# Attention and experts: turning P and the normalised O by one DMA, and projecting in three f16 products

**Trace summary.** How to read it: one execution, slowest core, us unless ns; L and a number is a source line. 1 busy time by engine, 2 the same in 40 slices (tenths; PEclk the granted TensorE clock), 3 DMA queues, 4 the chain that set the end, 5 groups by cost and what they waited for, 6 DMA issues and landing times. The chain is left out here.

```text
span 1127.3 us, 46562 instructions
## 1 busy us (share of the span) xinstructions
PE 1066.8 (95%) x13640; PEld 868.2 (77%) x13640; DVE 888.7 (79%) x3847; ACT 810.8 (72%) x2407; POOL 683.3 (61%) x1155
## 2 busy tenths in 40 slices
PE   4999999999999999999999999998499999999995
PEld 3888888888888888888888888886256666666664
DVE  4898898898988988989989889887765656565553
ACT  4777778777877787787778777875366666667562
POOL 5566566565665665655656656654047767767673
PEclk9999999999999999999999999999589999999998
DMA  3765555555555555555555555555001121111112
GB/s 102 121 106 109 109 100 114 105 106 111 106 103 114 100 109 107 101 114 106 105 112 105 104 113 100 111 102 86 0 11 29 29 58 37 37 56 29 50 54 66
DMA packets 307337, 96.83 MB, mean 86 GB/s; under 512 B 284256, under 2 KB 300640, under 8 KB 307296
## 3 DMA queue, kind: packets, MB, share of 16 engines
q1 hardware_dynamic: 306432, 94.16, 41.7%
q10 hardware_dynamic: 864, 2.16, 0.5%
HBM read 16.58 MB, written 4.19 MB: 18 GB/s over the span
## 5 line engine op out<-in xcount | busy, mean ns | idle before, releaser
L408 ACT ACTIVATE probs<-neg,negmax 128x120 f32<-128x120 f32 x1024 | 320.3, 383 | 157.7 <-DVE negmax L430 157.6
L430 DVE CUSTOM_DVE_ANT_0 neg<-bk_s,bias_sb 128x120 f32<-128x120 f32 x1024 | 227.5, 277 | 77.3 <-PE bk_s L550 73.7
L270 POOL CAST p_parts<-probs 128x480 f16<-128x480 f32 x256 | 150.2, 587 | 135.6 <-ACT probs L408 131.8
L1098 POOL TENSOR_TENSOR hid<-hid_f,hid 128x512 f16<-128x512 f32 x128 | 167.7, 1314 | 73.9 <-ACT hid L1052 72.9
L550 PE MATMUL bk_s<-qk 64*128 64x120 f32 x2048 | 181.4, 296 | 0.5 <-DVE negmax L430 0.5
L498 DVE TENSOR_TENSOR p_parts<-probs,p_parts 128x480 f16<-128x480 f32 x256 | 177.6, 694 | 0.7 <-POOL p_parts L270 0.5
L550 PEld LDWEIGHTS bk_s<-qk 64*128 64x128 f32 x2048 | 134.2, 186 | 45.4 <-issue 45.3
L589 PE MATMUL bk_y<-wp_sb,oT 128*128 128x128 f32 x1024 | 156.3, 275 | 0.0
L1152 DVE TENSOR_TENSOR hid_f<-bk_u,silu 128x512 f32<-128x512 f32 x128 | 88.3, 690 | 85.3 <-ACT silu L1045 35.0
L378 ACT COPY qk<-bk_a 128x496 f32<-128x496 f32 x256 | 144.7, 565 | 3.3 <-PE bk_a L537 3.3
L589 PEld LDWEIGHTS bk_y<-wp_sb,oT 128*128 128x128 f32 x1024 | 134.5, 191 | 0.2 <-ACT oT L371 0.2
(11 more groups left out here) (161 smaller groups left out, 3399.9 us busy)
## 6 DMA issues: line engine op xcount, KB each, us to landing
y_all<-y SPq DMA_DIRECT2D x128, 64.0 KB, 2.0
wst<-ffn_w SPq DMA_DIRECT2D x64, 96.0 KB, 2.3
x_sb<-x SPq DMA_DIRECT2D x64, 64.0 KB, 2.0
pT<-p_parts SPq DMA_TRANSPOSE x256, 3.1
out<-x_sb SPq DMA_DIRECT2D x16, 256.0 KB, 2.0
ctx_f<-ctx_t SPq DMA_DIRECT2D x64, 60.0 KB, 1.9
w_f<-wqkv_t ACTq DMA_DIRECT2D x3, 512.0 KB, 5.4
wp_sb<-wp_t ACTq DMA_DIRECT2D x1, 512.0 KB, 6.2
```

What stands on the lines that cost most here:

```text
L270: pool.tensor_copy(p_parts[g][:, 0, :, 0:K], probs[g % 2][:, :, :]).then_inc(p_hi_ready, 1)
L408: e = nc.scalar.activation(probs[g % 2][:, i, :], neg[g % 2][:, i, :], ACT.Exp, bias=negmax[g % 2][:, i:i + 1], scale=-1.0)
L430: r = nc.vector.tensor_tensor_reduce(out=neg[g % 2][:, i, :], in0=bk_s[i % 2][:, (i // 2) * K:(i // 2 + 1) * K], in1=bias_sb[:, :], scale= ...
L1098: nc.gpsimd.tensor_tensor(hid[1][par][:, ic, :], hid_f[ic % 2][:, :], hid[0][par][:, ic, :], ALU.subtract).then_inc(hid_lo_ready, 1)
```

**Starting point.**

| | before |
|---|---|
| median of 3 runs | 1128.38 us (1127.79 to 1129.33) |
| the profiled execution | 1129.07 us, span 1127.3 us |
| busy share of the span | TensorE 95%, weight load 77%, VectorE 79%, ScalarE 72%, GpSimd 61% |
| from one load of x to the next (a batch of four groups) | 407.76 to 419.63 us |
| DMA queue of data | 94.16 MB, 41.7% of 16 engines' time |
| one turn of P, from issue to landing | 3.1 us |

**Reference program.**

```python
x = x + xattn(layernorm(x), ctx, ctx, bias, Wq, Wk, Wv, Wp)   # x [64,128,128], ctx [64,120,128], 16 heads of 64
x = x + ffn(layernorm(x), gate_w, w_gate, w_up, w_down)

def xattn(queries, keys, values, attn_bias, Wq, Wk, Wv, Wp):
    q, k, v = split_heads(queries @ Wq.T), split_heads(keys @ Wk.T), split_heads(values @ Wv.T)
    scores = einsum('bhqd,bhkd->bhqk', q, k) * 128 ** -0.5 + attn_bias
    out = einsum('bhqk,bhkd->bhqd', softmax(scores), v)
    return merge_heads(out) @ Wp.T

def ffn(x, ...):   # 8 experts; each takes the top 32 of the 128 tokens of a batch
    affinity = softmax(x @ gate_w.T);  gating, idx = top_k(affinity over tokens, 32)
    x_e = (silu(x[idx] @ w_gate.T) * (x[idx] @ w_up.T)) @ w_down.T
    return zeros.at[idx].add(gating * x_e)
```

**Modification.** O after its normalisation is split by ScalarE (upper part) and GpSimd (lower part) into four more blocks of the buffer that holds the parts of P. One DMA then turns twelve blocks of 128x128 f16 (384 KB) in place of eight: P of the newest group and O of the group four steps older. TensorE's two turns of O, ScalarE's copy of them and one PSUM bank go; the bank becomes a second one for V. The projection uses f16 parts of Wp in three products for each pair of heads, two steps later than before. The turned blocks lie in the memory of the loaded weights. On TensorE, V is made right behind the scores; on VectorE the lower part of P comes last in a step; on GpSimd the upper part of a slot's last group moves from the start of the next slot to the end of its own.

```diff
-TURN_LAG = PV_LAG + 1
-PROJ_LAG = PV_LAG + 2
+SPLIT_LAG = PV_LAG + 1
+PROJ_LAG = PV_LAG + 4
...
+        BLOCKS = 2 * GH + 2 * GP
+        parts = [sb(f"parts{i}", [S, BLOCKS, 128], F16) for i in range(GROUPS)]
...
-        bk_a, bk_b, bk_o, bk_x, bk_y, bk_m = (bank(n) for n in ("bk_a", "bk_b", "bk_o", "bk_x", "bk_y", "bk_m"))
+        bk_b = [bank("bk_b0"), bank("bk_b1")]
+        bk_a, bk_o, bk_y, bk_m = (bank(n) for n in ("bk_a", "bk_o", "bk_y", "bk_m"))
...
# SyncE
+                if live(b5):
+                    sp.wait_ge(o_lo_ready, 4 * b5 + g5 + 1)
+                    alone(sp)
+                    if some(4 * b5 + g5 - GROUPS + 1):
+                        sp.wait_ge(proj_written, 4 * b5 + g5 - GROUPS + 1)
+                    alone(sp)
+                sp.dma_start_transpose(turned[g][:, blocks, :], parts[g][:, blocks, :].rearrange("p a b -> p (a b)")
+                                       ).then_inc(moved[g], 16)
...
# GpSimd
-                pool.memset(p_parts[i][:, :, :, K:], 0.0).then_inc(const_ready, 1)
+                pool.memset(parts[i][:, :, :], 0.0).then_inc(const_ready, 1)
...
+            def lower_o(t, g):
+
+                b5, g5 = behind(t, g, SPLIT_LAG)
+                if live(b5):
+                    n = 4 * b5 + g5
+                    pool.wait_ge(o_hi_ready, n + 1)
+                    pool.tensor_tensor(o_parts[g5][:, 1, :, :], o_sb[g5 % 2][:, :, :], o_parts[g5][:, 0, :, :],
+                                       ALU.subtract).then_inc(o_lo_ready, 1)
...
-                upper_parts(t - 1, GROUPS - 1)
+                lower_o(t, 0)
...
                 upper_parts(t, 0)
+                lower_o(t, 1)
...
+                upper_parts(t, 3)
...
# ScalarE
-                    nc.scalar.copy(oT[g4 % 2][:, :, :].rearrange("p a b -> p (a b)"),
-                                   bk_x[:, 0:GP * S]).then_inc(oT_ready, 1)
...
+                    act.wait_ge(o_ready, 4 * b5 + g5 + 1)
+                    if some(b5 + 1):
+                        act.wait_ge(moved[g5], 16 * (b5 + 1))
+                    alone(act)
+                    nc.scalar.copy(o_parts[g5][:, 0, :, :], o_sb[g5 % 2][:, :, :]).then_inc(o_hi_ready, 1)
...
# TensorE
+                    if some(4 * t + g - 1):
+                        pe.wait_ge(v_lo_ready, 4 * t + g - 1)
+                    c = 2 * HD + GH * DH * g
+                    product(bk_b[g % 2][0:K, 0:GH * DH], cT, (w_hi[:, c:c + GH * DH], w_lo[:, c:c + GH * DH])
+                            ).then_inc(v_written, 1)
...
+                    pe.wait_ge(moved[g4], 16 * (b4 + 2))
...
+                        nc.tensor.matmul(bk_y[:, 0:D], oh, wp_hi[:, at, :], start=(g4 == 0 and j == 0), stop=False)
+                        nc.tensor.matmul(bk_y[:, 0:D], oh, wp_lo[:, at, :], start=False, stop=False)
+                        m = nc.tensor.matmul(bk_y[:, 0:D], ol, wp_hi[:, at, :], start=False,
+                                             stop=(g4 == GROUPS - 1 and j == GP - 1))
...
-                        m = nc.tensor.transpose(bk_x[:, j * S:(j + 1) * S],
-                                                o_sb[g3 % 2][:, 2 * j:2 * j + 2, :].rearrange("p a b -> p (a b)"),
-                                                ident[:, :])
...
-                        m = nc.tensor.matmul(bk_y[:, 0:D], oT[g4 % 2][:, j, :], wp_sb[:, GP * g4 + j, :],
-                                             start=(g4 == 0 and j == 0), stop=(g4 == GROUPS - 1 and j == GP - 1))
...
# VectorE: the order of a step
+  neg; statistics; xn; x1; 1/sum; lower part of V; O; xn2; lower part of P
```

More of the change, by code:

```diff
@@ L17 @@
 PV_LAG = 4
-TURN_LAG = PV_LAG + 1
-PROJ_LAG = PV_LAG + 2
+SPLIT_LAG = PV_LAG + 1
+PROJ_LAG = PV_LAG + 4
+X1_GROUP = (PROJ_LAG + 3) % 4
 def cross_attention_moe_kernel(nc, x, ctx_t, bias, wqkv_t, wp_t, gate_t, ffn_w, out):
@@ L96, in attention @@
         wp_sb = sb("wp_sb", [2 * DH, PAIRS, D], F32)
+        wp_hi = sb("wp_hi", [2 * DH, PAIRS, D], F16)
+        wp_lo = sb("wp_lo", [2 * DH, PAIRS, D], F16)
         bias_sb = sb("bias_sb", [S, K], F32)
@@ L119, in attention @@
         probs = two("probs", [S, GH, K], F32)
-        p_parts = [sb(f"p_parts{i}", [S, 2, GH, 128], F16) for i in range(GROUPS)]
-        pT = [sb(f"pT{i}", [128, 2 * GH, S], F16) for i in range(GROUPS)]
+        BLOCKS = 2 * GH + 2 * GP
+        parts = [sb(f"parts{i}", [S, BLOCKS, 128], F16) for i in range(GROUPS)]
+        p_parts = [parts[i][:, 0:2 * GH, :].rearrange("p (a b) c -> p a b c", a=2) for i in range(GROUPS)]
+        w_f = sb("w_f", [D, 3 * HD], F32)
+        assert 3 * HD == GROUPS * BLOCKS * S // 2
+        turned = [w_f[:, i * BLOCKS * S // 2:(i + 1) * BLOCKS * S // 2].bitcast(F16).rearrange("p (a b) -> p a b", a=BLOCKS)
+                  for i in range(GROUPS)]
+        pT = [turned[i][:, 0:2 * GH, :] for i in range(GROUPS)]
+        oT = [turned[i][:, 2 * GH:, :] for i in range(GROUPS)]
+        o_sb = two("o_sb", [S, GH, DH], F32)
         rsum = sb("rsum", [S, GH], F32)
-        o_sb = two("o_sb", [S, GH, DH], F32)
-        oT = two("oT", [2 * DH, GP, S], F32)
-        w_f = sb("w_f", [D, 3 * HD], F32)
+        o_parts = [parts[i][:, 2 * GH:, :].rearrange("p (a b) (c d) -> p a (b c) d", a=2, c=2) for i in range(GROUPS)]
         bk_s = [bank("bk_s0"), bank("bk_s1")]
-        bk_a, bk_b, bk_o, bk_x, bk_y, bk_m = (bank(n) for n in ("bk_a", "bk_b", "bk_o", "bk_x", "bk_y", "bk_m"))
+        bk_b = [bank("bk_b0"), bank("bk_b1")]
+        bk_a, bk_o, bk_y, bk_m = (bank(n) for n in ("bk_a", "bk_o", "bk_y", "bk_m"))
         xn_turned, x2_turned, gate_out = bk_m[:, 0:128].bitcast(F16), bk_m[:, 128:256], bk_m[:, 256:256 + E]
@@ L132, in attention @@
         loaded_b, loaded_xc, loaded_ffn = sem("loaded_b"), sem("loaded_xc"), sem("loaded_ffn")
-        weight_parts = ((loaded_wq, slice(0, HD)), (loaded_wk, slice(HD, 2 * HD)), (loaded_wv, slice(2 * HD, 3 * HD)))
+        weight_parts = ((loaded_wv, slice(2 * HD, 3 * HD)), (loaded_wq, slice(0, HD)), (loaded_wk, slice(HD, 2 * HD)))
         const_ready = sem("const_ready")
@@ L150, in attention @@
         p_hi_ready, p_lo_ready = sem("p_hi_ready"), sem("p_lo_ready")
-        pT_moved = [sem(f"pT_moved{i}") for i in range(GROUPS)]
+        moved = [sem(f"moved{i}") for i in range(GROUPS)]
         pv_written, o_ready = sem("pv_written"), sem("o_ready")
-        oT_written, oT_ready = sem("oT_written"), sem("oT_ready")
+        o_hi_ready, o_lo_ready = sem("o_hi_ready"), sem("o_lo_ready")
+        wp_hi_ready, wp_ready = sem("wp_hi_ready"), sem("wp_ready")
         proj_written, x1_ready = sem("proj_written"), sem("x1_ready")
@@ L219, in turn @@
                 n = 4 * (t - 1) + g
[L220 to L226, removed]
-            def slot(t, par):
[L229 to L239, removed]
+                b5, g5 = behind(t, g, PV_LAG)
+                blocks = slice(0 if live(t - 1) else 2 * GH, BLOCKS)
+                if not live(t - 1) and not live(b5):
+                    return
+                if live(t - 1):
+                    sp.wait_ge(p_lo_ready, n + 1)
+                    alone(sp)
+                    if some(n - GROUPS + 1):
+                        sp.wait_ge(pv_written, n - GROUPS + 1)
+                    alone(sp)
+                if live(b5):
+                    sp.wait_ge(o_lo_ready, 4 * b5 + g5 + 1)
+                    alone(sp)
+                    if some(4 * b5 + g5 - GROUPS + 1):
+                        sp.wait_ge(proj_written, 4 * b5 + g5 - GROUPS + 1)
+                    alone(sp)
+                sp.dma_start_transpose(turned[g][:, blocks, :], parts[g][:, blocks, :].rearrange("p a b -> p (a b)")
+                                       ).then_inc(moved[g], 16)
+            def slot(t, par):
+                for g in range(GROUPS):
+                    turn(t, g)
+                    if g == 0 and live(t + 2):
+                        load_x(t + 2, par)
+                    if g == 1 and live(t + 1):
+                        load_ffn(t + 1, (par + 1) % 2)
             load_x(0, 0)
-            slots(sp, slot, end=B + 1, loop_end=loop_end - 2)
+            slots(sp, slot, end=B + 3, loop_end=loop_end - 2)
         @block.gpsimd
@@ L267, in upper_parts @@
                     if some(t - 1):
-                        pool.wait_ge(pT_moved[g], 16 * (t - 1))
+                        pool.wait_ge(moved[g], 16 * (t - 1))
                     alone(pool)
                     pool.tensor_copy(p_parts[g][:, 0, :, 0:K], probs[g % 2][:, :, :]).then_inc(p_hi_ready, 1)
+            def lower_o(t, g):
[5 more added lines that the diff above has]
+                                       ALU.subtract).then_inc(o_lo_ready, 1)
             def slot(t, par):
@@ L315, in slot @@
                 upper_parts(t, 1)
+                lower_o(t, 2)
                 if live(t):
@@ L326, in slot @@
                 upper_parts(t, 2)
+                lower_o(t, 3)
                 if live(t):
@@ L364, in step @@
```

(124 more changed lines are left out.)

**Estimate beforehand.** TensorE bounded attention's 2.97 us groups; after the change VectorE's 2.65 us was the floor, with 2.83 us taken. 36 us gained over 256 groups, less about 5 us at start and end, gave 1097 us, range 1064 to 1140 us.

**After the run.** New time over old: 0.963, so faster.

The changed kernel takes 1087.03 us (1084.95 to 1088.91) against 1128.24 us for the kernel before, now the median of four runs: the ratio is 0.963, with a 95% interval of 0.962 to 0.964, so 41 us are gained.

The account below looks back on a forecast made before the run.

Parts of the forecast that it names:

- TensorE's term: Attention on TensorE: six f16 products, about 0.30 us, replace 0.70 us of f32 turns and projection, leaving about 2.57 us a group.
- The limits behind TensorE: Attention, per group: VectorE keeps 2.65 us, GpSimd rises to 2.3 to 2.7 us, and GpSimd's work slows VectorE.
- The 0.86 us that the prediction took for this split: VectorE's split of P in the kernel before: 0.86 us beside GpSimd, cited as a sign that GpSimd slows VectorE.
- the forecast of 0.41 to 0.88 us: GpSimd in attention: the added 128x256 subtraction costs 0.41 to 0.88 us more a group.
- The prediction's way to a slower kernel: Attention: turns outgrowing their bytes, or GpSimd above 3 us, hold groups at 3.05 us, giving 1154 us; slower had chance 0.20.
- the DMA is not yet a limit: DMA queue in attention: a 384 KB turn takes 1.86 us by size, under a group's time; P has over two steps.
- 5 us lost at the ends: Start and end: longer clearing of buffers and two more steps of lag cost about 5 us.
- The steady term: Attention's 256 groups: each falls from 2.97 to 2.83 us, 0.14 x 256 = 36 us gained.
- VectorE's floor of 2.65 us: Attention: VectorE keeps all its operations, so a group takes at least 2.65 us, a gain of at most 82 us.

**Why the prediction was right, and what it left out.**

**The main cause.** The change gains 41 us (1128.24 to 1087.03 us) because TensorE's work for a group of heads became 0.37 us shorter (0.33 us of f16 products in place of 0.70 us), and because V's second bank and its new place in the order let the kernel use that time. In these runs neither gained without the other. With eight more f16 products for each group put back on TensorE, the changed kernel took 1146.26 us. With V put back to one bank and to its old places on TensorE, ScalarE and VectorE, it took 1132.95 us. Either loss is the whole gain. One limit of the second run: the projection kept its new place ahead of P times V and so stood right behind the scores, as it does in neither kernel; V's old place with the projection's old place was not run.

**TensorE's term was right.** The prediction replaced 0.70 us of f32 turns and projection by 0.30 us of f16 products; the trace shows 0.33 us. It put TensorE's need at 2.57 us a group, by taking 0.40 us off the whole group of 2.97 us; off TensorE's busy 2.94 us it would have been 2.54 us. In the run that took both later limits away (GpSimd's subtraction cut to 2 of 64 columns and the DMA to P's blocks), TensorE was busy for 198.52 us of 200 again. In that stretch and the next one, to 600 us, 154 groups passed in 400 us, and 396.82 busy us over 154 groups are 2.58 us. That this meets 2.57 us so closely is in part luck: the saving was 0.37 us and the start was 0.03 us too high.

**What it left out.** The prediction took TensorE's time as free for the taking and never priced V's second bank or the new order. They are worth 46 us: without them TensorE had the shorter list and stood idle for 14 us in each 200. With V still in its old places, the second bank alone brought 13 us back (1119.72 us), by cutting a ring of V, scores, maxima, lower part of V and V again. The place of the work brought the other 33 us. With V at the end of the step TensorE's matmuls waited 16.0 us in 400 for the blocks turned by the DMA and 14.8 us for GpSimd's lower part of the normalised x; with V between scores and projection the first is 3.1 us and the second is gone (on the weight loads 0.5 us of it is left). That the order of the three engines was the cause is shown by the run; which engine's order is not. GpSimd's new order stood in every run, so what it brought is open.

**The limits behind TensorE were named rightly, and one was missed.** The prediction said that VectorE and GpSimd stand near 2.65 us and would slow each other. VectorE is busy for 195.14 us of 200, and its split of P (the subtraction that makes P's lower part) went from 693 to 824 ns in the mean. The 0.86 us that the prediction took for this split was the longest of the stretch from 200 to 600 us before the change, where the median was 648 ns. GpSimd's subtraction took 672 ns, within the forecast of 0.41 to 0.88 us. With that subtraction cut to 2 of a head's 64 columns the split's median fell from 816 to 650 ns and the kernel to 1073.89 us. The Trainium skill says in "SBUF — State Buffer", section "SBUF: two separate sides", that a VectorE operation with two inputs in SBUF and a GpSimd operation that reads SBUF take turns by an exclusive lock. The trace agrees: the split, with both inputs in SBUF, grew from a longest 859 ns to 1130 ns, while the lower part of V, with one input in PSUM, went from a mean of 419 to 394 ns. The prediction's way to a slower kernel, DMA turns that grow faster than their bytes or GpSimd above 3 us a group, did not come: a turn grew by 0.20 us, and GpSimd was busy for 373.27 us over 144 groups from 200 to 600 us, 2.59 us each.

The step that failed is "the DMA is not yet a limit". The prediction had looked at the turn itself: 1.86 us of queue by size, where the trace has 1.44 us. It had not looked at what stands behind the turns. The loads of x and its context come late, VectorE's statistics wait for them (12.9 us between 40 and 690 us), and TensorE waits for turned blocks. With only P turned in the loop the kernel took 1074.65 us, so this costs about 12 us, though a turn fills the queue for only 1.44 us of a group's 2.78 us. The split stayed at 814 ns there, while the DMA share fell from 0.84 to 0.60: the larger DMA costs waits, and is not what slows the split. The same section of the Trainium skill says that engine ports and DMA ports cannot contend, and this run agrees, as far as its smaller DMA load can show.

**The two costs hide each other.** Cutting GpSimd's subtraction gains 13 us and cutting the DMA 12 us, but both together 38 us (1048.91 us); each is worth 25 to 26 us once the other is gone. After the first cut VectorE's wait for the loads grew from 12.9 to 22.6 us; after the second VectorE was full at 199.17 us of 200. So 38 us of what TensorE's shorter list could give are still held by these two.

**The sum.** The forecast was 36 us gained in the steady part and 5 us lost at the ends. Measured from the first to the last exponential, the gain is 48.6 us. The start costs 1.0 us and the drain, two steps longer, 6.7 us. The steady term was set too small by a quarter, because the group was put at 0.18 us above VectorE's floor of 2.65 us, all of it for the slowing of VectorE. That is more than it was: the stretch from 200 to 600 us holds 144 groups, 2.78 us each, and the forecast had 2.83 us. VectorE was busy for 390.10 us of this stretch, 2.71 us a group, so the slowing made about 0.06 us and waits the other 0.07 us; 8.2 us of its 9.9 us of idle time are the wait for the loads. So the allowance came near partly by luck: it was meant for one cost and covered two, and V's bank and order, which the whole gain hung on, were in the change but not in the sum.

**What to carry to other kernels.**

When the fullest engine's list is made shorter, look for the rings and waits that its fullness had hidden, and price the buffers and the order that cut them: here they decided between a gain of 41 us and none. When two costs stand on the next engine's path, take away both in one run before judging either, since each alone runs into the other. And when a DMA grows, look at the small loads that queue behind it, not only at its own landing.

**What was not expected of the hardware.**

A turn of 384 KB held SyncE's queue for 1.44 us against 1.24 us for 256 KB, so between these two sizes the cost is far from going by size.

The meeting of VectorE and GpSimd stretches both sides. Two pairs from the timeline of the changed kernel show the later of the two stretched: the split takes 0.89 us (its shortest is 0.64 us) beside GpSimd's lower part of the context, and GpSimd's lower part of the second normalised x takes 0.84 us beside the split.

```profile
406.01 0.41 POOL L332 TENSOR_TENSOR ctx_lo<-ctx_f,ctx_hi 128x120 f16<-128x120 f32 x1
406.06 0.89 DVE L542 TENSOR_TENSOR parts<-probs,parts 128x480 f16<-128x480 f32 x1
...
411.14 0.76 DVE L542 TENSOR_TENSOR parts<-probs,parts 128x480 f16<-128x480 f32 x1
411.35 0.84 POOL L361 TENSOR_TENSOR xg_lo<-xn,xg_hi 128x128 f32 x1
```

At the median of 200 to 600 us this lower part of x took 429 ns before the change and 840 ns after it, and 427 ns again with the subtraction of O cut down. With that subtraction whole and eight more products put back on TensorE it took 429 ns too, so what counts is which operations meet in time, not only how much work GpSimd has.
